# A three-layer block on eight cores: wider mask tiles and scale diagonals, halved zero-point rows, and one staging buffer moved to another tile

## The chip, the cores and the metric

The kernel runs on the 8 cores of one Trainium2 chip. Each core takes 1024 of the 8192 tokens and works through the same program; the cores exchange nothing. The metric is the device time of the slowest core, in microseconds.

## The reference

Three linear layers, each behind a layer norm and a residual add:

```python
x = x + 0.5 * ffn(layernorm(x))     # weights qweight * scales + scaled_zeros, groups of 128
x = x + attn(layernorm(x))          # weight * (32x32 block of mask has a nonzero), plus bias
x = x + 0.5 * ffn(layernorm(x))     # the same ffn weights again
```

`x` is 4 x 2048 x 4096, every weight matrix 4096 x 4096. `ffn` dequantizes integer weights with one scale and one zero point for each output and group of 128 inputs. `attn` zeroes each 32 x 32 block of its weight in which the mask sums to 0.

## The kernel before, in words

A core keeps its 1024 tokens in fp32 in SBUF (`R`). A layer is run in two halves of 512 tokens: the half is normalized and transposed into `xnT` (`emit_apply_transpose`), and then 16 rounds (`emit_mm_round`) follow, each for 256 output columns. A round takes its weights in four quarters of 8 k-tiles, each in one of three slabs (`arena`), with 32 matmuls for a quarter (L623), and adds the result into `R` (L664). Engines run their instructions in the written order; order between engines is by semaphores, and each buffer slot is guarded by the count of its last reader.

**The first half of layer 1** makes all weights on the fly. Behind the matmuls of each quarter `emit_dq_quarter` makes the weight quarter that is used three quarters later, 64 in all, three of them ahead of the first round. A weight quarter is two *units* (`oti` 0 and 1) of 128 x 1024 integers. For a unit GpSimd issues the load of a zero-point row (`zrow`, L311, two slots) and of the integers (`qbf`, L322, three slots), both converted by the DMA. It is then worked in two halves `h`: VectorE makes four scaled diagonals (`diag`, L341), TensorE does one matmul with the zero row (L357) and four with the diagonals (L362) into one of three PSUM banks, ScalarE copies the bank into the slab (L384). SyncE writes the finished slab to `scr_f` in DRAM (L391), from which all later ffn rounds load it.

**Mask sums** stand at the end of each of these 16 rounds (`emit_mask_work`): SyncE loads int8 tiles of the mask into two buffers `mb` (L409), VectorE sums each over blocks of 32 (L433), and when a row of 128 x 4096 is done, TensorE folds it into `psBM` (L446). SyncE has them behind the slab write of the round's last quarter, VectorE behind the `R` add, TensorE ahead of the next round's matmuls. The first load of a batch is issued at the end of the batch before.

**Between the halves** (`emit_bm_finalize`) 32 steps expand the block mask: ScalarE's queue loads a selector `sp` (L487), TensorE multiplies (L499), VectorE copies out (L508).

**The second half of layer 1** loads its weights from `scr_f` (L595), and in the same rounds the masked attention weights are made (`emit_attn_q`): 9 chunks of 128 x 1024 behind the matmuls of each of 14 rounds, 2 in the next. GpSimd loads a chunk into `wtb` (L525), VectorE expands the mask (L538) and multiplies (L542), SyncE writes it to `scr_a` (L548). The load of a chunk waits for the write of the chunk that had its slot. The slab loads of the next round stand behind these writes in SyncE's queue. The other four halves only load slabs and multiply.

Of the kernel before, what the change touches and what calls it, by code (L numbers as in the profile page):

```python
# [38 lines left out]
def build_nc():  # L39
    nc = bass.Bass("TRN2", target_bir_lowering=False)  # L40
# [71 lines left out]
    idn_load = [0]  # L112
# [22 lines left out]
    wr_a_guard = [0, 0, 0]  # L135
    mult_done = {}
    m_load = {}
    m_red = [0] * 256
    s1_done = [0] * 32
    bm_mm = [0] * 32  # L140
    n_mask_emitted = [0]
# [155 lines left out]
    def emit_dq_quarter(qidx, scl_gate):  # L297
# [5 lines left out]
        if True:  # L303
            for oti in range(2):
                ot = 2 * og + oti
                zslot = z_rr[0] % 2
                z_rr[0] += 1

                def f_gpz(g, og=og, ihq=ihq, oti=oti, ot=ot, zslot=zslot):
                    W(g, "g", eT, zrow_guard[zslot])  # L310
                    sZr[zslot].dma(g.dma_start(  # L311
                        out=zrow[zslot][:],
                        in_=zr[ot:ot + 1, 1024 * ihq:1024 * (ihq + 1)]))
                    zrow_load[(og, ihq, oti)] = (zslot, sZr[zslot].n)
# [12 lines left out]
                blk.gpsimd(f_gp)  # L327

                for h in range(2):
                    dslot = d_rr[0] % 2  # L330
                    d_rr[0] += 1
                    col = 32 * ot + 8 * ihq + 4 * h

                    def f_dv(v, col=col, dslot=dslot, scl_gate=scl_gate):
                        W(v, "v", sScl, scl_gate)
                        W(v, "v", sCst, idn_load[0])
                        W(v, "v", eT, diag_guard[dslot])
                        dst = diag4[dslot].rearrange("p (a b) -> p a b", b=128)
                        in0 = bass.AP(idnh_sb, 0, [[128, 128], [0, 4], [1, 128]])
                        in1 = bass.AP(scl_sb, col, [[1024, 128], [1, 4], [0, 128]])  # L340
                        diag_ready[dslot] = (eV, eV.inc(v.tensor_tensor(  # L341
                            dst, in0, in1, ALU.mult)))
                    blk.vector(f_dv)
                    dready = diag_ready[dslot]

                    b = dqb[0] % 3
                    dqb[0] += 1

                    def f_t(t_, og=og, ihq=ihq, oti=oti, h=h, b=b, qslot=qslot,
                            dslot=dslot, dready=dready):  # L350
                        zslot, zval = zrow_load[(og, ihq, oti)]
# [5 lines left out]
                        t_.matmul(psDQ[:, 512 * b:512 * (b + 1)], halfc[:],  # L357
                                  zrow[zslot][0:1, 512 * h:512 * (h + 1)],
                                  start=True, stop=False)
                        ins = None  # L360
                        for j in range(4):
                            ins = t_.matmul(  # L362
                                psDQ[:, 512 * b + 128 * j:512 * b + 128 * (j + 1)],
                                qbf[qslot][:, 512 * h + 128 * j:512 * h + 128 * (j + 1)],
                                diag4[dslot][:, 128 * j:128 * (j + 1)],
                                start=False, stop=(j == 3))
                        dq_mm[(og, ihq, oti, h)] = eT.inc(ins)
                        diag_guard[dslot] = eT.n
                        if h == 1:
                            qbf_guard[qslot] = eT.n  # L370
                            zrow_guard[zslot] = eT.n
                    blk.tensor(f_t)

                    slot = (4 * og + ihq) % 3

                    def f_ev(s, og=og, ihq=ihq, oti=oti, h=h, b=b, slot=slot):
                        W(s, "a", eT, dq_mm[(og, ihq, oti, h)])
                        W(s, "a", eT, slab_guard[slot])
                        W(s, "a", sWr3[slot], wr3_guard[slot])
                        dst = bass.AP(arena[slot], 1024 * h + 128 * oti,  # L380
                                      [[2048, 128], [256, 4], [1, 128]])
                        srcp = psDQ[:, 512 * b:512 * (b + 1)].rearrange(
                            "p (a c) -> p a c", a=4)
                        dq_free[b] = (eA, eA.inc(s.activation(dst, srcp, AF.Identity)))  # L384
                    blk.scalar(f_ev)
            arena_rdy[(og, ihq)] = eA.n
            slot = (4 * og + ihq) % 3

            def f_wr(s, og=og, ihq=ihq, slot=slot):
                W(s, "s", eA, arena_rdy[(og, ihq)])  # L390
                sWr3[slot].dma(s.dma_start(  # L391
                    out=bass.AP(scr_f, og * 128 * 8192 + 2048 * ihq,
                                [[8192, 128], [1, 2048]]),
                    in_=arena[slot][:]))
                wr3_guard[slot] = sWr3[slot].n
                wr_f[(og, ihq)] = (slot, sWr3[slot].n)
            blk.sync(f_wr)

    def emit_mask_load_one():
        blk = BLK()  # L400
        m = n_mask_emitted[0]
        nt, c = m // 8, m % 8
        slot = m % 2

        def f(eng, m=m, nt=nt, c=c, slot=slot):
            if m - 2 >= 0:
# [1 line left out]
            q = sMb[slot]  # L408
            q.dma(eng.dma_start(out=mbuf[slot][:],  # L409
                                in_=mask[128 * nt:128 * (nt + 1),  # L410
                                         512 * c:512 * (c + 1)]))
            m_load[m] = (q, q.n)
        blk.sync(f)
        n_mask_emitted[0] += 1

    def emit_mask_work(nmax):
        blk = BLK()
        nmax = min(nmax, 256)
        while n_red_emitted[0] < nmax:
            while n_mask_emitted[0] < min(n_red_emitted[0] + 2, 256):  # L420
                emit_mask_load_one()
            m = n_red_emitted[0]
            nt, c = m // 8, m % 8
            slot = m % 2

            def f(v, m=m, nt=nt, c=c, slot=slot):
# [4 lines left out]
                with nc.allow_low_precision(  # L431
                        reason="mask 0/1 block sums <=32, exact in bf16"):
                    ins = v.tensor_reduce(  # L433
                        S1[nt % 2][:, 16 * c:16 * (c + 1)],
                        mbuf[slot].rearrange("p (a b) -> p a b", b=32),
                        axis=AX.X, op=ALU.add)
                m_red[m] = eV.inc(ins)
                if c == 7:
                    s1_done[nt] = eV.n
            blk.vector(f)  # L440

            if c == 7:
# [10 lines left out]
    def emit_bm_finalize():  # L453
# [22 lines left out]
        bmT_done = eV.n  # L476

        for kt in range(32):
            pslot = 0

            def f_ld(s, kt=kt, pslot=pslot):
                W(s, "a", eT, scope_guard.get("dq_all", 0))
                W(s, "a", eV, scope_guard.get("dq_allv", 0))
                W(s, "a", eV, scope_guard.get("mask_all", 0))
                if kt >= 1:
                    W(s, "a", eT, selp_mm[kt - 1])
                sSelp[pslot].dma(s.dma_start(out=selp2[pslot][:],  # L487
                                             in_=selpad_d[:, 128 * kt:128 * (kt + 1)]))
                selp_ld[kt] = sSelp[pslot].n
# [182 lines left out]
    DQL = 2  # L672

    stM = ExitStack()
    mbuf = [stM.enter_context(nc.sbuf_tensor(f"mb{i}", [128, 512], mybir.dt.int8)) for i in range(2)]

    with nc.Block() as blk:
        holder["blk"] = blk
        scl_ready = emit_init()
        for t in range(8):  # L680
# [162 lines left out]
```

How the kernel before makes its waits and increments, by code:

```python
    def dma(self, instr):  # L28
        instr.then_inc(self.h, 16)
        self.n += 16
        return self.n
# [1 line left out]
    def inc(self, instr):  # L33
        instr.then_inc(self.h, 1)
        self.n += 1
        return self.n
# [66 lines left out]
    def W(eng, key, sem, val):  # L103
        if val is None or val <= 0:
            return
        k = (key, id(sem))
        if val > hwm.get(k, 0):
            eng.wait_ge(sem.h, val)
            hwm[k] = val
```

## Time and profile before

| | us |
|---|---|
| median of 2 runs (3278.28 to 3281.2) | 3279.74 |
| the profiled execution, its own time | 3265.93 |
| its span on the slowest core (core 3) | 3264.4 |
| first half of layer 1, rounds (about) | 190 to 1160 |
| transposes and mask expansion (about) | 1160 to 1269 |
| second half of layer 1 (about) | 1269 to 2056 |
| layers 2 and 3 (about) | 2056 to 3264 |

TensorE is busy for 1801.4 us (55% of the span), VectorE for 904.1 us (28%), ScalarE for 679.0 us (21%), GpSimd for 207.5 us (6%). Busy time is an average over stages with different limits; what a change is worth is read from the waits of its stage.

### The profile page before, as it was taken

Reading aid. Unit: us, or ns where it says so; the run is one execution under the profiler, and the core shown is the slowest. Engines: PE = TensorE matmul, PEld = TensorE weight load, DVE = VectorE, ACT = ScalarE, POOL = GpSimd, SP = SyncE. Lnnn points to the kernel's source line nnn. Section 1 sums busy time; section 2 is a strip of 40 time slices with the busy share of each in tenths; the row PEclk is TensorE's granted clock in tenths of the full one; section 3 lists DMA queues with packets and bytes.
Section 4 is the critical chain, followed back from the end, with each engine's and each line's share of the span. In section 5 each row is a group of like instructions: output and inputs, shape, how many; then the busy total and the mean of one; then the engine's idle time right before and its main releaser. Section 6 shows DMA issues by size and latency. Waiting matters only on the chain.

```text
span 3264.4 us, 37329 instructions; the slowest of 8 cores (3235.2 to 3264.4 us)
## 1 busy us (share of the span) xinstructions
PE 1801.4 (55%) x14785; PEld 1434.2 (44%) x14785; DVE 904.1 (28%) x1476; ACT 679.0 (21%) x656; POOL 207.5 (6%) x392
## 2 busy tenths in 40 slices
PE   0245535535534522233332424599876978997987
PEld 0133323323323311222231313488765856886876
DVE  1543333333333331233333232300122222002000
ACT  0554534544544420000000000400210022003000
POOL 0011111111111000000000010000000000000000
PEclk9987767767767756566666756699988988997998
DMA  7123322332332222656555565155333533552566
GB/s 219 40 61 81 96 83 79 95 84 74 100 85 74 72 36 60 123 116 140 123 132 129 130 138 126 33 145 147 111 91 89 144 91 97 143 145 76 143 226 194
DMA packets 159306, 356.51 MB, mean 109 GB/s; under 512 B 25712, under 2 KB 58656, under 8 KB 157088
## 3 DMA queue, kind: packets, MB, share of 16 engines
q1 hardware_dynamic: 89712, 193.11, 18.7%
q0 software_dynamic: 41200, 67.68, 12.3%
q10 hardware_dynamic: 28224, 93.34, 10.0%
q8 instruction: 121, 1.98, 0.3%
q14 instruction: 49, 0.40, 0.1%
HBM read 304.27 MB, written 83.89 MB: 119 GB/s over the span
## 4 chain that ended last, share of the span: by engine, by line
PE 48%; DMA 23%; DVE 10%; ACT 9%; issue 7%; another core or an unknown queue 2%; SPq 0%; DVEq 0%; ACTq 0%; POOL 0%; POOLq 0%
PE psMM L623 42%; DMA mb<-mask 8%; DMA wtb<-wt_t 4%; DMA slab<-scr_f 4%; ACT L384 4%; DMA scr_a<-wtb 4%; DVE S L433 3%; ACT slab L384 2%; DVE stats L216 2%; PE psDQ L279 2%; ACT xnb L264 2%; DMA sp<-selpad 2%; DVE wtb L542 2%; PE psMM L632 1%
## 5 line engine op out<-in xcount | busy, mean ns | idle before, releaser
L623 PE MATMUL psMM<-slab,xnT 128*128 128x256 bf16 x12288 | 1475.1, 285 | 566.9 <-DMA slab<-scr_f 527.5
L623 PEld LDWEIGHTS psMM<-slab,xnT 128*128 128x128 bf16 x12288 | 1246.5, 102 | 777.4 <-issue 586.7
L664 DVE TENSOR_TENSOR R<-R,psMM 128x512 f32<-128x512 f32 x192 | 123.3, 683 | 1227.8 <-PE psMM L632 1227.8
L384 ACT ACT_TABLE_LOAD x256 | 328.4, 1283 | 484.5 <-PE psDQ L362 480.4
L245 ACT ACT_TABLE_LOAD x24 | 30.8, 1283 | 1260.3 <-DVE mv L238 1260.3
L341 DVE TENSOR_TENSOR diag<-idnh_sb,scl_sb 128x512 bf16<-128x512 bf16 x256 | 172.7, 691 | 335.0 <-PE psDQ L362 335.0
L446 PE MATMUL psBM<-S,nbsel_sb 128*128 128x128 bf16 x32 | 8.5, 265 | 442.3 <-DVE S L433 442.3
L433 DVE TENSOR_REDUCE S<-mb 128x16 bf16<-128x512 int8 x256 | 171.2, 684 | 280.3 <-DMA mb<-mask 279.3
L357 PE MATMUL psDQ<-zrow,halfc 1*128 1x512 bf16 x256 | 99.5, 389 | 201.0 <-DVE diag L341 145.6
L446 PEld LDWEIGHTS psBM<-S,nbsel_sb 128*128 128x128 bf16 x32 | 3.3, 104 | 447.3 <-issue 447.3
L279 PE MATMUL psDQ<-idn_sb,xnb 128*128 128x128 bf16 x768 | 95.5, 303 | 164.2 <-ACT xnb L264 134.0
L264 ACT ACT_TABLE_LOAD x48 | 61.6, 1283 | 560.7 <-PE psMM L623 458.7
L279 PEld LDWEIGHTS psDQ<-idn_sb,xnb 128*128 128x128 bf16 x768 | 73.0, 136 | 186.4 <-issue 186.4
L384 ACT ACTIVATE slab<-psDQ 128x512 bf16<-128x512 f32 x256 | 152.8, 597 | 2.9
L292 DVE CAST xnT<-psDQ 128x512 bf16<-128x512 f32 x192 | 119.3, 684 | 116.9 <-PE psDQ L279 116.9
L542 DVE TENSOR_TENSOR wtb<-wtb,bexp 128x1024 bf16<-128x1024 bf16 x128 | 88.6, 692 | 193.1 <-DMA wtb<-wt_t 184.6
L216 DVE BATCH_NORM_STATS2 stats<-R 128x6 f32<-128x512 f32 x192 | 116.3, 678 | 60.7 <-DMA R<-x_in 60.2
L357 PEld LDWEIGHTS psDQ<-zrow,halfc 1*128 1x128 bf16 x256 | 23.3, 91 | 237.4 <-issue 230.8
L525 POOL DMA_DIRECT2D wtb<-wt_t x128 | 70.7, 553 | 846.0 <-DMA scr_a<-wtb 770.4
L311 POOL DMA_DIRECT2D zrow<-zr x128 | 63.5, 496 | 949.5 <-PE psDQ L362 905.4
L362 PE MATMUL psDQ<-diag,qbf 128*128 128x128 bf16 x1024 | 104.6, 226 | 0.0
L264 ACT ACTIVATE xnb<-R,nmi,istd 128x2048 bf16<-128x2048 f32 x48 | 100.5, 2093 | 0.6
(29 smaller groups left out, 357.4 us busy)
## 6 DMA issues: line engine op xcount, KB each, us to landing
slab<-scr_f SPq DMA_DIRECT2D x96, 512.0 KB, 4.5
slab<-scr_f ACTq DMA_DIRECT2D x96, 512.0 KB, 4.1
qbf<-qw POOLq DMA_DIRECT2D x128, 256.0 KB, 3.5
scr_f<-slab SPq DMA_DIRECT2D x64, 512.0 KB, 2.8
wtb<-wt_t POOLq DMA_DIRECT2D x128, 256.0 KB, 5.5
scr_a<-wtb SPq DMA_DIRECT2D x128, 256.0 KB, 3.2
slab<-scr_a SPq DMA_DIRECT2D x64, 512.0 KB, 4.0
slab<-scr_a ACTq DMA_DIRECT2D x64, 512.0 KB, 4.1
```

The costliest lines, as they stand in the source:

```text
L216: eV.inc(v.bn_stats(stats6[:, lane + 6 * c: lane + 6 * c + 6], bass.AP(R, t * D + 512 * c, [[8 * D, 128], [1, 512]])))
L264: apply_done[t] = eA.inc(s.activation(xb[:], bass.AP(R, t * D + 2048 * kh, [[8 * D, 128], [1, 2048]]), AF.Identity, scale=istd[:, t:t + 1] ...
L279: ins = t_.matmul(psDQ[:, 512 * b + 128 * j:512 * b + 128 * (j + 1)], xb[:, 128 * (4 * kq + j):128 * (4 * kq + j + 1)], idn_sb[:], start=T ...
L292: dq_free[b] = (eV, eV.inc(v.tensor_copy(dst, src)))
L341: diag_ready[dslot] = (eV, eV.inc(v.tensor_tensor(dst, in0, in1, ALU.mult)))
L357: t_.matmul(psDQ[:, 512 * b:512 * (b + 1)], halfc[:], zrow[zslot][0:1, 512 * h:512 * (h + 1)], start=True, stop=False)
L362: ins = t_.matmul(psDQ[:, 512 * b + 128 * j:512 * b + 128 * (j + 1)], qbf[qslot][:, 512 * h + 128 * j:512 * h + 128 * (j + 1)], diag4[dslo ...
L384: dq_free[b] = (eA, eA.inc(s.activation(dst, srcp, AF.Identity)))
L433: ins = v.tensor_reduce(S1[nt % 2][:, 16 * c:16 * (c + 1)], mbuf[slot].rearrange("p (a b) -> p a b", b=32), axis=AX.X, op=ALU.add)
L542: mult_done[ch] = eV.inc(v.tensor_tensor(wtb[wslot][:], wtb[wslot][:], bexp[0][:], ALU.mult))
L623: ins = t_.matmul(psMM[:, 1024 * pg + 256 * tb:1024 * pg + 256 * (tb + 1)], xnT[:, 512 * kt + 128 * tb:512 * kt + 128 * (tb + 1)], arena[s ...
L664: eV.inc(v.tensor_tensor(dst, dst, src, ALU.add))
```

## The change

Five edits, all of one kind: the same SBUF space cut in another way.

- `zrow`: the two slots hold 512 elements, half a unit's row, so a unit takes both slots, with one load for each half `h`. A slot is free when the unit before has done the same half.
- `diag`: one VectorE instruction makes the eight diagonals of a unit (128 x 1024) in place of two that make four each; still two slots.
- Mask tiles are 128 x 1024 in place of 128 x 512: 128 loads and sums in place of 256, still in two buffers.
- `sp` gets a second slot.
- `wtb` has two slots in place of three.

```diff
-                def f_gpz(g, og=og, ihq=ihq, oti=oti, ot=ot, zslot=zslot):
-                    W(g, "g", eT, zrow_guard[zslot])
-                    sZr[zslot].dma(g.dma_start(
-                        out=zrow[zslot][:],
-                        in_=zr[ot:ot + 1, 1024 * ihq:1024 * (ihq + 1)]))
+                def f_gpz(g, og=og, ihq=ihq, oti=oti, ot=ot):
+                    for h in range(2):
+                        zslot = z_rr[0] % 2
+                        z_rr[0] += 1
+                        W(g, "g", eT, zrow_guard[zslot])
+                        sZr[zslot].dma(g.dma_start(
+                            out=zrow[zslot][:],
+                            in_=zr[ot:ot + 1, 1024 * ihq + 512 * h:
+                                   1024 * ihq + 512 * (h + 1)]))
...
-                        in0 = bass.AP(idnh_sb, 0, [[128, 128], [0, 4], [1, 128]])
-                        in1 = bass.AP(scl_sb, col, [[1024, 128], [1, 4], [0, 128]])
+                    in0 = bass.AP(idnh_sb, 0, [[128, 128], [0, 8], [1, 128]])
+                    in1 = bass.AP(scl_sb, col0, [[1024, 128], [1, 8], [0, 128]])
...
-                        diag_guard[dslot] = eT.n
+                        zrow_guard[zslot] = eT.n
                         if h == 1:
+                            diag_guard[dslot] = eT.n
                             qbf_guard[qslot] = eT.n
-                            zrow_guard[zslot] = eT.n
...
-                                         512 * c:512 * (c + 1)]))
+                                         1024 * c:1024 * (c + 1)]))
...
-            pslot = 0
+            pslot = kt % 2
...
-                if kt >= 1:
-                    W(s, "a", eT, selp_mm[kt - 1])
+                if kt >= 2:
+                    W(s, "a", eT, selp_mm[kt - 2])
...
-            wslot = ch % 3
+            wslot = ch % 2
...
-            emit_mask_work(16 * (og + 1))
+            emit_mask_work(8 * (og + 1))
```

GpSimd's queue in the middle of the first half of layer 1, before; a unit is one `zrow` load and one `qbf` load:

```order
L315 UNCONDITIONAL_BRANCH
L311 DMA zrow0<-zr 1x16x64 [waits eT]
L327 UNCONDITIONAL_BRANCH
L322 DMA qbf1<-qw 128x1024
L315 UNCONDITIONAL_BRANCH
L311 DMA zrow1<-zr 1x16x64 [waits eT]
L327 UNCONDITIONAL_BRANCH
L322 DMA qbf2<-qw 128x1024
```

The same place after the change:

```order
L316 UNCONDITIONAL_BRANCH
L311 DMA zrow0<-zr 1x16x32 [waits eT]
L311 DMA zrow1<-zr 1x16x32 [waits eT]
L328 UNCONDITIONAL_BRANCH
L323 DMA qbf0<-qw 128x1024
L316 UNCONDITIONAL_BRANCH
L311 DMA zrow0<-zr 1x16x32 [waits eT]
L311 DMA zrow1<-zr 1x16x32 [waits eT]
L328 UNCONDITIONAL_BRANCH
L323 DMA qbf1<-qw 128x1024
```

The `qbf` load of a unit now stands behind a load into `zrow1`, whose last reader is the second half of the unit directly before; before, the slot's last reader was two units back.

GpSimd's queue at the start of the attention chunks, before:

```order
L525 DMA wtb0<-wt_t 128x1024 [waits eT,eV]
L530 UNCONDITIONAL_BRANCH
L525 DMA wtb1<-wt_t 128x1024
L530 UNCONDITIONAL_BRANCH
L525 DMA wtb2<-wt_t 128x1024
L530 UNCONDITIONAL_BRANCH
L525 DMA wtb0<-wt_t 128x1024 [waits sWa0]
```

And after:

```order
L526 DMA wtb0<-wt_t 128x1024 [waits eT,eV]
L531 UNCONDITIONAL_BRANCH
L526 DMA wtb1<-wt_t 128x1024
L531 UNCONDITIONAL_BRANCH
L526 DMA wtb0<-wt_t 128x1024 [waits sWa0]
L531 UNCONDITIONAL_BRANCH
L526 DMA wtb1<-wt_t 128x1024 [waits sWa1]
```

The third chunk of a round is no longer loaded ahead; it waits for the write of the first (`sWa0`).

## Rows read from the trace of the kernel before

**Rows 1.** Waits, whole span: who waited for whom, us, times, longest.

```profile
PE psMM L623 <- DMA slab<-scr_f: 527.5, 19, 41.0
PE psBM L446 <- DVE S L433: 442.3, 32, 18.5
PE psDQ L357 <- DMA qbf<-qw: 7.9, 6, 2.3
```

**Rows 2.** Groups by line: count, busy us, mean ns, idle before and its cause.

```profile
L384 ACT ACT_TABLE_LOAD x256 | 328.4, 1283 | 484.5 <-PE psDQ L362 480.4
L384 ACT ACTIVATE slab<-psDQ 128x512 bf16<-128x512 f32 x256 | 152.8, 597 | 2.9
L508 DVE CAST bmsel<-psDQ 128x128 bf16<-128x128 f32 x32 | 9.3, 292 | 62.4 <-PE psDQ L499 62.4
```

**Rows 3.** Timeline of one dequantizing round: start us, us, engine, line, work [idle before <-releaser].

```profile
617.24 5.37 PE L623 MATMUL psMM<-slab,xnT 128*128 128x256 bf16 x32
...
627.92 0.56 POOL L322 DMA_DIRECT2D qbf<-qw  x1
...
631.61 0.37 PE L357 MATMUL psDQ<-zrow,halfc 1*128 1x512 bf16 x1 [1.88 <-DMA qbf<-qw]
...
632.56 0.40 PE L362 MATMUL psDQ<-diag,qbf 128*128 128x128 bf16 x4
...
633.49 0.50 POOL L311 DMA_DIRECT2D zrow<-zr  x1 [3.95 <-PE psDQ L362]
...
634.59 0.58 PE L357 MATMUL psDQ<-zrow,halfc 1*128 1x512 bf16 x1 [0.55 <-ACT slab L384]
...
635.50 4.79 PE L623 MATMUL psMM<-slab,xnT 128*128 128x256 bf16 x32
...
651.15 0.40 PE L362 MATMUL psDQ<-diag,qbf 128*128 128x128 bf16 x4
...
656.80 21.43 SPq L409 DMA_DIRECT2D mb<-mask  x16
659.68 1.28 DVE L433 TENSOR_REDUCE S<-mb 128x16 bf16<-128x512 int8 x2 [7.96 <-DMA mb<-mask]
...
679.39 0.69 DVE L433 TENSOR_REDUCE S<-mb 128x16 bf16<-128x512 int8 x1 [1.56 <-DMA mb<-mask]
```

**Rows 4.** Stretches: busy by engine, then TensorE's granted clock, DMA share, GB/s.

```profile
606.00:617.00 11.00, 0.26 (x1) 0.10 (x1) 5.46 (x9) 0.00 (x0) 0.00 (x0) 0.50 0.16 48
634.00:636.00 2.00, 1.45 (x9) 0.89 (x9) 0.88 (x2) 1.97 (x3) 0.54 (x1) 0.60 0.29 54
```

**Rows 5.** DMA issues: KB each, median us to landing.

```profile
mb<-mask SPq DMA_DIRECT2D x256, 64.0 KB, 1.9
slab<-scr_f SPq DMA_DIRECT2D x96, 512.0 KB, 4.5
```

**Rows 6.** Timeline: first and last step of the three weight quarters ahead of round 1.

```profile
124.85 0.58 PE L357 MATMUL psDQ<-zrow,halfc 1*128 1x512 bf16 x1 [124.85 <-DVE diag L341]
...
148.34 0.60 ACT L384 ACTIVATE slab<-psDQ 128x512 bf16<-128x512 f32 x1
```

**Rows 7.** Timeline: second and last of the 32 mask expansion steps.

```profile
1200.58 0.27 PE L499 MATMUL psDQ<-bmT,sp 128*128 128x128 bf16 x1 [1.96 <-DMA sp<-selpad]
...
1269.26 0.27 PE L499 MATMUL psDQ<-bmT,sp 128*128 128x128 bf16 x1 [1.99 <-DMA sp<-selpad]
```

**Rows 8.** Timeline of the nine attention chunks in one round of the second half.

```profile
1508.57 0.69 DVE L542 TENSOR_TENSOR wtb<-wtb,bexp 128x1024 bf16<-128x1024 bf16 x1 [0.17 <-DVE bexp L538]
...
1511.86 0.53 POOL L525 DMA_DIRECT2D wtb<-wt_t  x1 [23.93 <-DMA scr_a<-wtb]
...
1517.30 0.69 DVE L542 TENSOR_TENSOR wtb<-wtb,bexp 128x1024 bf16<-128x1024 bf16 x1 [3.91 <-DMA wtb<-wt_t]
...
1535.90 0.69 DVE L542 TENSOR_TENSOR wtb<-wtb,bexp 128x1024 bf16<-128x1024 bf16 x1 [3.87 <-DMA wtb<-wt_t]
...
1542.68 15.72 PE L623 MATMUL psMM<-slab,xnT 128*128 128x256 bf16 x128 [36.28 <-DMA slab<-scr_f]
```

More of the change, by code:

```diff
@@ L137, in build_nc @@
     m_load = {}
-    m_red = [0] * 256
+    m_red = [0] * 128
     s1_done = [0] * 32
@@ L327, in emit_dq_quarter, with f_dv @@
                 blk.gpsimd(f_gp)
-                for h in range(2):
[L330 to L338, printed above, removed]
-                        in0 = bass.AP(idnh_sb, 0, [[128, 128], [0, 4], [1, 128]])
-                        in1 = bass.AP(scl_sb, col, [[1024, 128], [1, 4], [0, 128]])
[L341 to L344, printed above, removed]
+                dslot = d_rr[0] % 2
+                d_rr[0] += 1
+                col0 = 32 * ot + 8 * ihq
+                def f_dv(v, col0=col0, dslot=dslot, scl_gate=scl_gate):
+                    W(v, "v", sScl, scl_gate)
+                    W(v, "v", sCst, idn_load[0])
+                    W(v, "v", eT, diag_guard[dslot])
+                    dst = diagB[dslot].rearrange("p (a b) -> p a b", b=128)
+                    in0 = bass.AP(idnh_sb, 0, [[128, 128], [0, 8], [1, 128]])
+                    in1 = bass.AP(scl_sb, col0, [[1024, 128], [1, 8], [0, 128]])
+                    diag_ready[dslot] = (eV, eV.inc(v.tensor_tensor(
+                        dst, in0, in1, ALU.mult)))
+                blk.vector(f_dv)
+                dready = diag_ready[dslot]
+                for h in range(2):
                     b = dqb[0] % 3
@@ L350, in f_t @@
                             dslot=dslot, dready=dready):
-                        zslot, zval = zrow_load[(og, ihq, oti)]
+                        zslot, zval = zrow_load[(og, ihq, oti, h)]
                         W(t_, "t", sQbf[qslot], qbf_load[(og, ihq, oti)])
@@ L357, in f_t @@
                         t_.matmul(psDQ[:, 512 * b:512 * (b + 1)], halfc[:],
-                                  zrow[zslot][0:1, 512 * h:512 * (h + 1)],
+                                  zrow[zslot][0:1, 0:512],
                                   start=True, stop=False)
@@ L401, in emit_mask_load_one @@
         m = n_mask_emitted[0]
-        nt, c = m // 8, m % 8
+        nt, c = m // 4, m % 4
         slot = m % 2
@@ L417, in emit_mask_work @@
         blk = BLK()
-        nmax = min(nmax, 256)
+        nmax = min(nmax, 128)
         while n_red_emitted[0] < nmax:
-            while n_mask_emitted[0] < min(n_red_emitted[0] + 2, 256):
+            while n_mask_emitted[0] < min(n_red_emitted[0] + 2, 128):
                 emit_mask_load_one()
             m = n_red_emitted[0]
-            nt, c = m // 8, m % 8
+            nt, c = m // 4, m % 4
             slot = m % 2
@@ L433, in f @@
                     ins = v.tensor_reduce(
-                        S1[nt % 2][:, 16 * c:16 * (c + 1)],
+                        S1[nt % 2][:, 32 * c:32 * (c + 1)],
                         mbuf[slot].rearrange("p (a b) -> p a b", b=32),
@@ L437, in f @@
                 m_red[m] = eV.inc(ins)
-                if c == 7:
+                if c == 3:
                     s1_done[nt] = eV.n
             blk.vector(f)
-            if c == 7:
+            if c == 3:
                 def f_t(t_, nt=nt):
@@ L674, in build_nc @@
     stM = ExitStack()
-    mbuf = [stM.enter_context(nc.sbuf_tensor(f"mb{i}", [128, 512], mybir.dt.int8)) for i in range(2)]
+    mbuf = [stM.enter_context(nc.sbuf_tensor(f"mb{i}", [128, 1024], mybir.dt.int8)) for i in range(2)]
     with nc.Block() as blk:
@@ L685, in build_nc @@
                for i in range(3)]
-        zrow = [stB.enter_context(nc.sbuf_tensor(f"zrow{i}", [1, 1024], BF16))
+        zrow = [stB.enter_context(nc.sbuf_tensor(f"zrow{i}", [1, 512], BF16))
                 for i in range(2)]
-        diag4 = [stB.enter_context(nc.sbuf_tensor(f"diag{i}", [128, 512], BF16))
+        diagB = [stB.enter_context(nc.sbuf_tensor(f"diag{i}", [128, 1024], BF16))
                  for i in range(2)]
@@ L713, in build_nc @@
         bmsel_sb = stS.enter_context(nc.sbuf_tensor("bmsel", [128, 4096], BF16))
-        selp2 = [stS.enter_context(nc.sbuf_tensor("sp0", [128, 128], BF16))]
+        selp2 = [stS.enter_context(nc.sbuf_tensor(f"sp{i}", [128, 128], BF16))
+                 for i in range(2)]
         stA = ExitStack()
         wtb = [stA.enter_context(nc.sbuf_tensor(f"wtb{i}", [128, 1024], BF16))
-               for i in range(3)]
+               for i in range(2)]
         bexp = [stA.enter_context(nc.sbuf_tensor("bexp0", [128, 1024], BF16))]
@@ L721, in build_nc @@
         xnT_gate = eV.n
-        scope_guard["mask_all"] = m_red[255]
+        scope_guard["mask_all"] = m_red[127]
         emit_bm_finalize()
```

6 lines of the change are left out of this document (2 added, 4 removed).

## The prediction, made before the changed kernel was run

> **What bounds the kernel now.** I read the stretches by stage first, then the waits, then one round of each stage in the timeline. TensorE is busy 55% of the span, so the answer lies in what it waits for. The two large waits are on slabs from `scr_f` (527.5 us) and on the mask sums (442.3 us in 32 waits) [rows 1]. Each belongs to a serial chain, and all five edits touch such a chain or its cover.
>
> In a dequantizing round the matmuls and weight quarters run from 617.24 to 651.55 us, 34.3 us. ScalarE then finishes its evictions, because each takes 1.28 us of table load and 0.60 us of copy [rows 2], four to a quarter. SyncE, queued behind them, issues the mask loads at 656.80. The last sum ends at 680.08, so the mask part takes 23.3 us, with TensorE idle [rows 3]. The waits of TensorE on `qbf` are only 7.9 us in 6 [rows 1]: unit loads are early enough today.
>
> In the second half of layer 1 the 9 chunks come after the round's matmuls and ahead of the next round's slab loads, so their whole length is on the path: the multiply of the first starts at 1508.57 and of the ninth at 1535.90, 27.3 us, and TensorE starts again at 1542.68 after 36.3 us idle [rows 8].
>
> **The change part by part, by the profiled execution (3265.9 us).**
>
> *Zero rows.* A unit's two `zrow` loads now wait for the two halves of the unit directly before, and its `qbf` load is queued behind the second. Thus no unit's integers are on their way before TensorE has finished the previous unit. The price is in three rows: a unit's last matmul group ends at 632.96 (632.56 + 0.40), GpSimd starts the `zrow` load at 633.49, 0.53 us later, and takes 0.50 us; a `qbf` load issued at 627.92 let TensorE start at 631.61, 3.7 us later [rows 3]. Sum: 0.53 + 0.50 + 3.7 = 4.7 us from the end of a unit to the start of the next. Between the units of one quarter nothing covers it, as both stand in a row on TensorE. Between quarters 32 matmuls lie there, which cover it: 4.8 to 5.4 us where they start at a lowered clock [rows 3]. Behind the unit stand those matmuls in TensorE's queue; ScalarE waits too, but has slack now: 3.8 us of evictions for a unit against a period over 6.
>
> The clock adds to that. A unit without waits takes 1.35 us (631.61 to 632.96) [rows 3]. After 11 us with almost no matmul the granted clock is 0.50, and around 635 us, after waits of a few us only, it is 0.60 on average [rows 4], and there the first matmul of a half takes 0.58 us in place of 0.37 [rows 3]. Both are mixtures of the levels 1.2 and 2.4 GHz. I take it that a 4.7 us stop lowers the clock each time. Then the unit behind a stop takes 1.35 x 0.58/0.37 = 2.1 us, and the quarter's matmuls 4.8 us.
>
> The Trainium skill says the same more sharply (TensorE: Matmul & The Clock Gate, "HAM oscillation — how this bites in real kernels"): where each tile's compute is followed by a DMA wait of 3 to 5 us, the array starts every tile at half clock. The 0.50 of the long stop agrees; no row here has a stop of just 4.7 us. Were it not so, a quarter would cost some 0.8 us less.
>
> Round, new: 5.4 first matmuls + 4 x (1.35 + 4.7 + 2.1) + 3 x 4.8 + 0.4 bias = 52.8 us against 34.3: **+18.5**. The tail to the mask loads shrinks: before 656.80 - 651.55 = 5.3 us; now the last two evictions of 1.9 us start as the unit's first half is done, about 1 us before its end, so 2.8 + 0.5 = 3.3: **-2.0**.
>
> *Mask tiles.* From 659.68 to 679.39 two sums and two loads repeat seven times, 2.82 us a pair: one sum of 0.69 us, then 2.1 us of load (median 1.9 to landing) [rows 3, 5]. A sum twice as wide is not in the trace. At least it takes 0.69, at most 1.37. With 0.292 us for 128 columns [rows 2] and 0.69 for 512, a column costs 1.03 ns, which makes 1.2 us; I take that. A 128 KB load takes at least the 1.9 us of 64 KB and at most the 4.5 us of 512 KB [rows 5]; the line between them gives +0.3 to 0.4. Pair: 1.2 + 2.1 + 0.3 = 3.6 us. Eight tiles, the first loaded ahead: 3.2 + 3 x 3.6 + 1.2 = 15.2 us for 23.3: **-8.1** (bounds: 12 and 23 us, so -11 to 0).
>
> A round thus changes by 18.5 - 2.0 - 8.1 = +8.4, and 15 rounds by **+126**. The sixteenth has one quarter (+5.4) and its mask batch alone at its end, two tiles loaded ahead (-9): **-4**. Ahead of the first round stand six units, now 124.85 to 148.94 [rows 6], 24.1 us; new: 1.5 for wider sums and diagonal + 6 x 2.1 + 5 x 4.7 + 2.8 = 40.4: **+16**.
>
> *Diagonals.* 128 instructions of about 1.2 us for 256 of 0.69: less VectorE work, which TensorE's stop for `qbf` now covers. If that cover were gone, the first half of a unit would wait 0.5 us longer. Taken as **0**.
>
> *Selector.* From 1200.58 to 1269.26 are 30 steps of 2.29 us, 2.0 of it waiting for `sp` [rows 7]. With two loads in flight a step takes half: 31 x 1.14 = **-35** (bounds: 0, if the loads do not overlap, to -50). Next to end is the chain of matmul and copy, 0.27 + 0.29 us with their signals.
>
> *`wtb` with two slots.* A slot's cycle is multiply, write to `scr_a`, load. The first chunk's multiply starts at 1508.57, its slot is loaded again from 1511.86, and the fourth chunk starts at 1517.30: 8.73 us [rows 8]. With three slots the ninth starts 2 2/3 cycles after the first, with two exactly four: 4 x 8.73 = 34.9 for 27.3, +7.6 a round, 14 rounds: **+106**. From below 0, if the DMA engines and not the latency set the pace; from above the mean cycle of today's crowded queue, 27.3 x 3/8 = 10.2: 40.9, +13.6 a round, +190. Fewer transfers are in flight, so I stay by the uncrowded first cycle. Behind these waits are the slab loads, and TensorE waits for them.
>
> Sum: 126 - 4 + 16 + 0 - 35 + 106 = **+209**, 3265.9 + 209 = 3475. The median of the runs is 13.8 us above the profiled one, so **3489 us**, 6.4% more.
>
> **The rivals.**
>
> *Two slots are enough for `wtb`.* Then the last term is 0 and the time 3383. For it: today's cycles grow from 8.7 to a mean of 10.2, so the transfers do hinder each other. Against it: the first cycle of a round, with the least traffic, is still 8.7, and the four cycles are in series. The Trainium skill's advice (Trainium Kernel Development and Optimization, "Best Practices") is to double-buffer so that DMA overlaps compute; two slots are that, but here the write back is a third stage. No run here shows it. Chance 0.09.
>
> *The mask stage wins: faster.* If GpSimd's loads stayed ahead of TensorE, only the mask (15 x -8.1, -9), the selector (-35) and `wtb` (+106) remain: -60, 3220; with `wtb` free too 3114. It decides at a growth of about 1 us per weight quarter (60/64). For it: TensorE hardly waits for `qbf` today. Against it: the queue order leaves no load in flight. Chance 0.04.
>
> *Everything latency, all at the low clock.* Cycle 10.2 in `wtb` (+84), and the unit ahead of each stop and the matmuls slower as well (61 times 0.8 to 1.5 us, 50 to 90): 3600 to 3660; half of it 3575. For it: the granted clock falls after small gaps already. Against it: bursts of 7 us and more lie between the stops. Chance 0.12.
>
> **How the numbers follow.** The forecast has 0.75, with 3410 to 3560 as its own range. The range of 3385 to 3590 takes in half of the rival above and the edge of the one below. Within 2%, which is about what a measurement can tell from no change, means under 3345: that needs `wtb` free and the stop shorter than worked out, 0.05. Faster by over 2%: 0.03. Slower by over 2%: 0.92.
>
> **What would show it.** TensorE's waits for `qbf`: from 7.9 us to about 64 x 4.7 = 300. Its waits for mask sums: 442 down to about 300. Round period in the first half up from 63 to 71 us, in the second from 53 to 61. Selector steps of 1.15 us. The forecast is wrong in its largest term if `qbf` waits stay small, and in its second if the ninth chunk starts under 30 us after the first.

## The result and the profile after

The changed kernel takes **1.081 times** the time of the kernel before (95% interval 1.079 to 1.083). Seven of its 12 runs, and with them the median of 3618.6 us, come from executions in which one die ran at a lower clock; the ratio leaves these out, and so do the times given below. The others lie between 3538.6 and 3550.0 us, against 3277.9 at the lowest for the kernel before in the same comparison. The forecast was 3489 us (3385 to 3590): right in sign and inside the range, but short in size. In the profiled executions the loss is 3543.6 - 3265.9 = 277.7 us, where +209 had been worked out.

The waits of the changed kernel's slowest core (core 7), whole span (who waited for whom: us, times, longest):

```profile
POOL zrow L311 <- PE psDQ L363: 1128.8, 193, 123.0
...
PE psMM L624 <- DMA slab<-scr_f: 607.2, 19, 43.3
...
PE psDQ L358 <- DMA qbf<-qw: 337.8, 93, 6.1
...
PE psBM L447 <- DVE S L434: 292.2, 32, 12.6
```

TensorE's wait for `qbf` has grown from 7.9 us to 337.8, the one for the mask sums has shrunk from 442.3 to 292.2, and the one for slabs has grown from 527.5 to 607.2 [rows 1]. GpSimd itself stands still for TensorE in 193 of the 256 `zrow` loads: that is the new wait, and the `qbf` load is queued behind it.

One stretch of a dequantizing round after the change (start us, us, engine, line, work, [idle before <-releaser]):

```profile
600.81 0.37 PE L358 MATMUL psDQ<-zrow,halfc 1*128 1x512 bf16 x1 [0.88 <-DMA qbf<-qw]
...
603.17 0.56 POOL L323 DMA_DIRECT2D qbf<-qw  x1
...
606.73 0.58 PE L358 MATMUL psDQ<-zrow,halfc 1*128 1x512 bf16 x1 [4.57 <-DMA qbf<-qw]
...
608.71 5.13 PE L624 MATMUL psMM<-slab,xnT 128*128 128x256 bf16 x32
...
609.93 0.56 POOL L323 DMA_DIRECT2D qbf<-qw  x1
...
611.80 28.17 SPq L392 DMA_DIRECT2D scr_f<-slab  x3
...
614.69 0.37 PE L358 MATMUL psDQ<-zrow,halfc 1*128 1x512 bf16 x1 [0.84 <-DMA qbf<-qw]
...
628.66 0.37 PE L358 MATMUL psDQ<-zrow,halfc 1*128 1x512 bf16 x1 [0.47 <-DMA qbf<-qw]
...
640.06 13.93 SPq L410 DMA_DIRECT2D mb<-mask  x8
...
654.41 1.22 DVE L434 TENSOR_REDUCE S<-mb 128x32 bf16<-128x1024 int8 x1 [0.82 <-DMA mb<-mask]
...
655.83 5.46 PE L624 MATMUL psMM<-slab,xnT 128*128 128x256 bf16 x32
```

This is the pattern of [rows 3] with the load no longer ahead. The first unit of the quarter starts at 600.81. The next unit's integers are asked for only at 603.17 and TensorE goes on at 606.73, after 4.57 us of standing still. A quarter lasts 13.9 us (600.81 to 614.69, and again to 628.66). The mask part, from 640.06 to the end of its last sum at 655.63, now takes 15.6 us in place of 23.3.

What the stop does to the clock, in stretches of the same round (busy us of PE, PEld, DVE, ACT, POOL, then TensorE's granted clock, DMA share, GB/s):

```profile
602.40:606.70 4.30, 0.00 (x0) 0.00 (x1) 1.09 (x1) 3.01 (x4) 1.17 (x3) 0.79 0.26 61
606.70:609.00 2.30, 2.27 (x12) 1.17 (x13) 0.00 (x0) 1.07 (x1) 0.49 (x1) 0.50 0.00 0
609.00:612.00 3.00, 3.00 (x17) 2.17 (x16) 1.23 (x1) 2.69 (x4) 1.03 (x2) 0.55 0.24 44
612.00:614.60 2.60, 1.84 (x17) 1.40 (x15) 0.00 (x0) 0.00 (x0) 0.00 (x0) 1.00 0.77 245
```

TensorE did nothing in the first of these, and its granted clock fell from 2.4 GHz to 1.2 before that stretch ended (0.79 is the mixture). It stays at 0.50 for the whole next unit and for about the first 3 of the 5.13 us of matmuls behind it (0.55 is the mean of the third stretch), and is back at 1.00 for the rest. The last row also shows a slab write running (245 GB/s) just while the next unit's integers are being loaded. Whether it matters is tested below.

The groups that answer to [rows 2], and the new sizes (count, then busy us, mean ns, idle before and its cause):

```profile
L624 PE MATMUL psMM<-slab,xnT 128*128 128x256 bf16 x12288 | 1536.1, 292 | 649.2 <-DMA slab<-scr_f 607.2 <-DMA slab<-scr_a 35.5 <-DVE xnT L292 6.5
...
L385 ACT ACT_TABLE_LOAD x256 | 328.4, 1283 | 711.4 <-PE psDQ L363 709.1
L341 DVE TENSOR_TENSOR diag<-idnh_sb,scl_sb 128x1024 bf16<-128x1024 bf16 x128 | 155.2, 1223 | 535.0 <-PE psDQ L363 535.0
...
L434 DVE TENSOR_REDUCE S<-mb 128x32 bf16<-128x1024 int8 x128 | 152.9, 1216 | 252.9 <-DMA mb<-mask 252.2
```

ScalarE's table loads cost what they did, but ScalarE now idles 711 us ahead of them. The wide sum takes 1.216 us and the wide diagonals 1.223.

The DMA issues (size, median us to landing):

```profile
qbf<-qw POOLq DMA_DIRECT2D x128, 256.0 KB, 3.4
scr_f<-slab SPq DMA_DIRECT2D x64, 512.0 KB, 3.6
wtb<-wt_t POOLq DMA_DIRECT2D x128, 256.0 KB, 4.6
...
mb<-mask SPq DMA_DIRECT2D x128, 128.0 KB, 2.1
```

A mask tile twice as large lands after 2.1 us in place of 1.9 [rows 5].

The attention chunks of one round of the second half, and the matmuls behind them (columns as above):

```profile
1475.66 0.69 DVE L543 TENSOR_TENSOR wtb<-wtb,bexp 128x1024 bf16<-128x1024 bf16 x1 [0.17 <-DVE bexp L539]
...
1483.28 0.69 DVE L543 TENSOR_TENSOR wtb<-wtb,bexp 128x1024 bf16<-128x1024 bf16 x1 [4.47 <-DMA wtb<-wt_t]
...
1506.46 0.69 DVE L543 TENSOR_TENSOR wtb<-wtb,bexp 128x1024 bf16<-128x1024 bf16 x1 [3.72 <-DMA wtb<-wt_t]
...
1515.11 1.23 PE L624 MATMUL psMM<-slab,xnT 128*128 128x256 bf16 x5 [41.62 <-DMA slab<-scr_f]
```

First to ninth chunk is 30.8 us in place of 27.3, and TensorE stands 41.6 us in place of 36.3 [rows 8]. Two later rounds had 32.2 and 33.4 us.

By stages, on core 3 of both profiled executions:

| stage | before, us | after, us | change | worked out |
|---|---|---|---|---|
| to the last fold of the mask sums | 1160.4 | 1384.1 | +224 | +138 |
| mask expansion, to the second half's matmuls | 109 | 75 | -34 | -35 |
| second half of layer 1, to the start of its last round | 770 | 857 | +87 | +106 |
| the rest | 1224.6 | 1224.5 | 0 | 0 |
| span | 3264.4 | 3540.2 | +276 | +209 |

So the gap lies in the first stage (86 us more than worked out), and the `wtb` term gives 19 of it back.

### The profile page after: what moved, and what is told of

The parts are those of the page before. It is cut to its first block, busy times and chain, and to the rows that moved or that the text cites. A ratio compares the mean times of both kernels' runs of the same rounds, so it can differ in the third digit from the quotient of the medians.

```text
span 3542.1 us, 36832 instructions; the slowest of 8 cores (3523.5 to 3542.1 us)
## 1 busy us (share of the span) xinstructions
PE 1911.9 (54%) x14785; PEld 1482.8 (42%) x14785; DVE 869.5 (25%) x1220; ACT 679.0 (19%) x656; POOL 266.1 (8%) x520
## 4 chain that ended last, share of the span: by engine, by line
PE 46%; DMA 29%; DVE 8%; issue 8%; ACT 4%; another core or an unknown queue 2%; POOL 2%; SPq 0%; DVEq 0%; ACTq 0%; POOLq 0%
PE psMM L624 38%; DMA qbf<-qw 9%; DMA wtb<-wt_t 7%; DMA mb<-mask 4%; DMA scr_a<-wtb 4%; DMA slab<-scr_f 4%; PE psDQ L358 2%; PE psDQ L363 2%; DVE S L434 2%; DVE stats L216 2%; PE psDQ L279 2%; ACT xnb L264 2%; POOL zrow L311 2%; PE psMM L633 1%
## 5 line engine op out<-in xcount | busy, mean ns | idle before, releaser
L624 PE MATMUL psMM<-slab,xnT 128*128 128x256 bf16 x12288 | 1536.1, 292 | 649.2 <-DMA slab<-scr_f 607.2
L624 PEld LDWEIGHTS psMM<-slab,xnT 128*128 128x128 bf16 x12288 | 1279.9, 105 | 889.4 <-issue 668.9
L358 PE MATMUL psDQ<-zrow,halfc 1*128 1x512 bf16 x256 | 125.9, 492 | 470.2 <-DMA qbf<-qw 337.8
L341 DVE TENSOR_TENSOR diag<-idnh_sb,scl_sb 128x1024 bf16<-128x1024 bf16 x128 | 155.2, 1223 | 535.0 <-PE psDQ L363 535.0
L245 ACT ACT_TABLE_LOAD x24 | 30.8, 1283 | 1301.9 <-DVE mv L238 1301.9
L434 DVE TENSOR_REDUCE S<-mb 128x32 bf16<-128x1024 int8 x128 | 152.9, 1216 | 252.9 <-DMA mb<-mask 252.2
L311 POOL DMA_DIRECT2D zrow<-zr x256 | 125.4, 490 | 1138.9 <-PE psDQ L363 1128.8
L264 ACT ACT_TABLE_LOAD x48 | 61.6, 1283 | 554.1 <-PE psMM L624 457.5
L447 PE MATMUL psBM<-S,nbsel_sb 128*128 128x128 bf16 x32 | 8.4, 264 | 292.2 <-DVE S L434 292.2
L363 PE MATMUL psDQ<-diag,qbf 128*128 128x128 bf16 x1024 | 130.0, 266 | 0.0
L363 PEld LDWEIGHTS psDQ<-diag,qbf 128*128 128x128 bf16 x1024 | 73.5, 114 | 87.4 <-issue 87.4
```

Of the source, the lines that this page charges most:

```text
L264: apply_done[t] = eA.inc(s.activation(xb[:], bass.AP(R, t * D + 2048 * kh, [[8 * D, 128], [1, 2048]]), AF.Identity, scale=istd[:, t:t + 1] ...
L311: sZr[zslot].dma(g.dma_start(out=zrow[zslot][:], in_=zr[ot:ot + 1, 1024 * ihq + 512 * h: 1024 * ihq + 512 * (h + 1)]))
L341: diag_ready[dslot] = (eV, eV.inc(v.tensor_tensor(dst, in0, in1, ALU.mult)))
L358: t_.matmul(psDQ[:, 512 * b:512 * (b + 1)], halfc[:], zrow[zslot][0:1, 0:512], start=True, stop=False)
L363: ins = t_.matmul(psDQ[:, 512 * b + 128 * j:512 * b + 128 * (j + 1)], qbf[qslot][:, 512 * h + 128 * j:512 * h + 128 * (j + 1)], diagB[dslo ...
L434: ins = v.tensor_reduce(S1[nt % 2][:, 32 * c:32 * (c + 1)], mbuf[slot].rearrange("p (a b) -> p a b", b=32), axis=AX.X, op=ALU.add)
```

## The experiments

The theory to test: the loss is the `qbf` load queued behind a `zrow` wait that reaches only one unit back, plus the missing third `wtb` slot; mask tiles and selector are gains. The rivals: two `wtb` slots are enough; more and smaller zero-row loads, or the wide diagonals, are the cost. First each edit alone on the kernel before.

**The mask tiles alone.**

```diff
-                                         512 * c:512 * (c + 1)]))
+                                         1024 * c:1024 * (c + 1)]))
...
-            emit_mask_work(16 * (og + 1))
+            emit_mask_work(8 * (og + 1))
```

> The kernel before with the wide mask tiles alone. My account: the mask part of a round falls from 23.3 us to about 15.6 us (as in the trace of the changed kernel), 16 times, so some -125 us: about 3155 us. Rival (the pace of the mask part is set by bytes, so wider tiles only make each load longer): no gain, 3280 us.

Measured: 3149.2 to 3156.2 us, ratio 0.959 (0.952 to 0.966). Its waits:

```profile
PE psBM L446 <- DVE S L433: 317.7, 32, 14.7
```

TensorE's wait for mask sums falls from 442.3 us [rows 1] to 317.7, which is 125 of the 128 us gained (3149.2 against 3277.2 us at the lowest for the kernel before). A load takes almost the same time at both sizes (1.9 and 2.1 us for 64 and 128 KB), so half as many serial loads are the gain.

**Two slots for `wtb` alone.**

```diff
-            wslot = ch % 3
+            wslot = ch % 2
```

> The kernel before with two wtb slots alone. My account (three steps of a slot in series: multiply, write, load): the ninth chunk starts 31 to 35 us after the first in place of 26 to 27, +5 to +8 us in each of 14 rounds, so 3350 to 3385 us. Rival (two slots are enough, the DMA engines set the pace): the same 26 to 27 us and 3280 us.

Measured: 3363.4 and 3370.0 us, ratio 1.024 (1.014 to 1.034); +86 us at the lowest. Its waits:

```profile
DVE wtb L542 <- DMA wtb<-wt_t: 298.6, 96, 7.0
```

VectorE's wait for `wtb` was 184.6 us before. The second-half stage on core 3 lasts 855 us, 85 more than before. The rival that two slots are enough (no change) has fallen.

**A second selector slot alone.** There was no room for it beside three `wtb` slots, so it lies in `S1[0]`, a mask-sum buffer that is dead after the last fold; that adds a wait for the fold ahead of the selector loads.

```diff
-            pslot = 0
+            pslot = kt % 2
...
+                W(s, "a", eT, bm_mm[31])
+                if kt >= 2:
+                    W(s, "a", eT, selp_mm[kt - 2])
```

> The kernel before with the second selector slot alone; with three wtb slots there is no room for it, so it lies in a buffer of the mask sums (S1) that is dead by then. My account: 31 steps of 2.29 us become 1.15 us, -35 us, 3245 us. Rival (the selector loads do not overlap): 3280 us.

Only one time can be compared, 3252.6 us, against 3277.2 at the lowest for the kernel before (-25), so there is no interval. The trace gives the term without it: on core 3, from the last fold to the second half's matmuls, it is 73.8 us in place of 109.0, -35. The wait that is left on the slowest core:

```profile
PE psDQ L500 <- DMA sp<-selpad: 18.1, 14, 1.7
```

**Halved zero rows alone**, the `zrow` edits of the diff.

> The kernel before with the halved zero rows alone, narrow diagonals and narrow mask tiles kept. My account: this is the whole loss of the first stage. A weight quarter takes 13.9 us as in the changed kernel for 8.5, 61 times, and the six units ahead of round 1 cost +16: some +330 to +360 us, 3610 to 3640 us; TensorE waits some 340 us for qbf. Rival (the loss needs the wide diagonals or mask tiles as well, this edit alone is hidden behind ScalarE's evictions, which take 7.5 us a quarter): under 3350 us.

Measured: 3605.6, 3605.7, 3611.4 and 3656.8 us, ratio 1.101 (1.090 to 1.112), 328 us over the kernel before at the lowest. Its waits, from the execution of 3656.8 us:

```profile
PE psDQ L358 <- DMA qbf<-qw: 319.5, 69, 6.3
```

The same wait as in the changed kernel, and without the wide diagonals. The four single edits add up to -128 + 86 - 25 + 328 = +261 at the lowest times (the selector by its one time); together they cost 3538.6 - 3277.9 = +261. That the two agree to a microsecond is luck: the times of the kernel before alone spread from 3265.9 to 3310.8 us. The traces bear it out with less noise. TensorE's last fold of the mask sums, mean of the eight cores, comes at 1159.1 us before, at 1046.7 with the mask tiles alone (-112), at 1493.4 with the zero rows alone (+334), and at 1379.9 in the changed kernel: +221, where the two add up to +222. The edits hardly interact, and nothing is left for the diagonals.

**The diagonals undone in the changed kernel** (two instructions of 128 x 512 for a unit again).

> The changed kernel with the narrow diagonals back (two instructions for a unit). My account: diagonals are made while TensorE waits for qbf, so no difference to the changed kernel: 3535 to 3560 us. Rival (fewer, longer VectorE instructions pay or cost something): at least 20 us off on either side.

Measured: 3556.3 and 3557.9 us, ratio 1.085 (1.075 to 1.095). The interval holds the changed kernel's 1.081, but is 1% wide on each side. The traces are sharper: the last fold comes at 1379.3 us (mean of the eight cores), 0.6 us from the changed kernel's 1379.9. The diagonals cost nothing, as taken (0).

**Four zero-row slots of 512**, with the diagonals narrow again to make room. As many zero-row loads as in the changed kernel, but a slot's last reader is again two units back.

```diff
-                        zslot = z_rr[0] % 2
+                        zslot = z_rr[0] % 4
```

> The changed kernel with narrow diagonals and four zero-row slots of 512, so as many loads as in the changed kernel, but a look-ahead of two units as before. My account (the look-ahead is the cost, not the number of loads): the other edits remain, -129 +85 -26 by the runs of each alone, so 3278 - 70 = about 3210 us. Rival (the 128 added loads at 0.49 us on GpSimd and their latency cost time by themselves): 3280 us or more.

Measured: 3214.3 to 3227.0 us, ratio 0.982 (0.975 to 0.989), 324 us below the changed kernel. Its waits:

```profile
PE psDQ L358 <- DMA qbf<-qw: 18.6, 16, 3.0
```

This parts the two readings of the zero rows. The number of loads is unchanged and the cost is gone: what counted was how far back GpSimd's wait reached. The last fold comes at 1052.4 us (mean of the eight cores), 6 us later than with the mask tiles alone, so the added loads cost that at most.

**The `qbf` load issued ahead of the two `zrow` loads** in the changed kernel; GpSimd's two steps swap places and nothing else changes.

> The changed kernel, but GpSimd issues a unit's qbf load ahead of its two zero-row loads. It then waits only for the second last unit, and the zero rows (1.7 us to landing) alone are late. My account: the stop between the units of a quarter falls from 4.6 us to about 2 us and the matmuls cover the other: a quarter of about 10 us in place of 13.9, so 3545 - 250 - 13: 3265 to 3310 us. Rival (the late zero row is what TensorE waits for, the integers only come last by the profile): 3500 us or more.

Measured: 3302.5, 3309.5 and 3322.2 us, ratio 1.010 (1.002 to 1.018), so 236 of the 328 us come back by the order of three instructions. Its waits:

```profile
PE psDQ L358 <- DMA zrow<-zr: 152.4, 70, 5.8
```

The timeline of one of its quarters:

```profile
651.64 0.37 PE L358 MATMUL psDQ<-zrow,halfc 1*128 1x512 bf16 x1 [1.95 <-DMA zrow<-zr]
...
652.79 0.37 PE L358 MATMUL psDQ<-zrow,halfc 1*128 1x512 bf16 x1 [0.45 <-DMA zrow<-zr]
...
653.32 5.32 PE L624 MATMUL psMM<-slab,xnT 128*128 128x256 bf16 x32
```

TensorE no longer waits for integers at all, only for the 1 KB rows: 1.95 + 0.45 us a quarter in place of 4.6. The quarter is 10.25 us long here (648.33 to 658.58). The middle of the three times is at the upper end of the expected range and the highest is 12 us above it; the rows show the mechanism as expected.

**Why the stage lost more than worked out: a try with the slab writes.** The last stretch above shows a slab write on top of the load behind the matmuls. In this kernel three of four slab writes are held until TensorE has done the first half of the second unit of the next quarter.

```diff
+                    if oti == 1 and h == 0 and held:
+                        held.pop()(dq_mm[(og, ihq, 1, 0)])
...
-            def f_wr(s, og=og, ihq=ihq, slot=slot):
+            def f_wr(s, og=og, ihq=ihq, slot=slot, val=0):
+                W(s, "s", eT, val)
```

> The changed kernel, but three of four slab writes to scr_f are held back until the next quarter's second unit has begun. Today such a write starts 2 us after the qbf load that follows the quarter, and that load takes 4.8 us until TensorE starts, where the other one takes 3.6 us. My account (the two transfers share the DMA engines): the quarters whose writes are held lose 1.1 us, 45 times, so 3545 - 50 = 3495 us. Rival (that load is late because of the matmuls beside it or its place, not the write): 3545 us.

Measured: 3542.0, 3557.4, 3572.1 and 3579.5 us, ratio 1.087 (1.078 to 1.096): no gain, where some 45 us had been expected. Nor do the traces show one: the last fold comes at 1380.4 us (mean of the eight cores), against 1379.9. Its timeline on the slowest core, core 5:

```profile
602.87 5.32 PE L633 MATMUL psMM<-slab,xnT 128*128 128x256 bf16 x32
...
604.08 0.56 POOL L325 DMA_DIRECT2D qbf<-qw  x1
...
608.25 0.37 PE L360 MATMUL psDQ<-zrow,halfc 1*128 1x512 bf16 x1
...
610.61 0.56 POOL L325 DMA_DIRECT2D qbf<-qw  x1
...
614.71 0.58 PE L360 MATMUL psDQ<-zrow,halfc 1*128 1x512 bf16 x1 [5.11 <-DMA qbf<-qw]
...
615.96 33.13 SPq L397 DMA_DIRECT2D scr_f<-slab  x4
...
638.14 0.56 POOL L325 DMA_DIRECT2D qbf<-qw  x1
...
643.69 0.58 PE L360 MATMUL psDQ<-zrow,halfc 1*128 1x512 bf16 x1 [6.56 <-DMA qbf<-qw]
```

A held write is issued at 615.96, 0.1 us after the first half of the second unit, and so 2 us ahead of the load behind the matmuls; the next ones are issued at 629.27 and 644.95. Beside the loads that nothing covers there is no write. All the same these take 4.10 us (610.61 to 614.71) and 5.55 us (638.14 to 643.69) here, where the changed kernel's row has 3.56 (603.17 to 606.73).

The expectation had gone wrong at its start: it read the 4.8 us of the load behind the matmuls from core 7 of the changed kernel and took it for all cores. The wait for `qbf` on core 2 of the same execution:

```profile
PE psDQ L358 <- DMA qbf<-qw: 320.9, 69, 5.4
```

Core 7 has 93 such waits, core 2 and four others have 69. In the rounds, the load behind the matmuls leaves TensorE waiting 27 times on core 7 (29.8 us), 8 and 11 times on cores 3 and 1, and 3 times on the other five. The write is beside that load on every core, 1.9 us after its issue. Yet the load lands after 4.2 us on core 7 and after 3.2 to 3.7 on the others (medians), where the loads that nothing covers have 3.1 to 3.3.

So the write by itself does not explain the late load, and there were 12.7 us a core to win (mean), not 45. With the writes held 7.8 us of these waits are left, while the uncovered loads take 0.1 us longer from issue to TensorE (3.81 for 3.72, means of all cores). What makes the loads of one core slow in one execution (core 7 here, core 5 with the writes held) is open.

**The clock.** In the changed kernel, 32 matmuls of 256 columns with results that nobody reads are put into the next free PSUM bank behind the first unit of a quarter, where TensorE would stand still.

```diff
+                            if oti == 0:
+                                bn = dqb[0] % 3
+                                W(t_, "t", dq_free[bn][0], dq_free[bn][1])
+                                for _ in range(32):
+                                    t_.matmul(psDQ[:, 512 * bn:512 * bn + 256],
+                                              idn_sb[:], nbsel_sb[:],
+                                              start=True, stop=True)
```

> The changed kernel with 32 idle matmuls of 256 columns (into a free PSUM bank, results unused) behind each unit that stands before the uncovered stop, so that TensorE is busy for some 3.4 of its 4.6 us. My account (the stop lowers the granted clock, the second unit then takes 2.0 us for 1.35 and the quarter's matmuls 5.4 for 3.7): the second unit gains 0.65 us, but the wait behind the matmuls grows by what they gain, since the next load ends at the same time after the unit: -0.7 us in each of 61 quarters, -45 us, about 3500 us, with L624 well below its 1536 us busy. Rival (the clock does not follow the stop, or the added matmuls delay the unit): 3545 us or more.

Measured: 3481.6 to 3485.5 us, ratio 1.058 (1.054 to 1.063): 57 us less than the changed kernel at the lowest, with 281 us of added matmuls on TensorE. One quarter's matmuls in its timeline:

```profile
602.59 3.66 PE L631 MATMUL psMM<-slab,xnT 128*128 128x256 bf16 x32
```

The group of all such matmuls (count, busy us, mean ns, idle before and its causes):

```profile
L631 PE MATMUL psMM<-slab,xnT 128*128 128x256 bf16 x12288 | 1455.1, 283 | 651.0 <-DMA slab<-scr_f 611.0 <-DMA slab<-scr_a 33.5 <-DVE xnT L292 6.5
```

32 matmuls take 3.66 us here, 5.13 in the changed kernel; the group is 81 us shorter. The second unit of a quarter takes 1.35 to 1.50 us by the means of the cores, for 2.19, and the last fold comes at 1309.8 us in place of 1379.9 (mean of the eight cores). The lowered clock behind each stop is thus a price of its own, 57 us by the times and 70 by the last fold, that the wait rows do not hold: they count only the standing still.

**The two gains without the losses:** the kernel before with the wide mask tiles and the second selector slot in `S1[0]`; zero rows, diagonals and `wtb` as before.

> The kernel before with the two edits that gain: wide mask tiles and a second selector slot (in the dead S1 buffer), zero rows of 1024, narrow diagonals and three wtb slots kept. If the edits are independent: 3278 - 129 - 26 = about 3123 us, 4.7% under the kernel before. Rival (the edits share a gain): above 3145 us.

Measured: 3129.8 to 3144.1 us, ratio 0.952 (0.950 to 0.955). It beats both kernels. Its waits:

```profile
PE psBM L446 <- DVE S L433: 332.1, 32, 15.7
...
PE psDQ L500 <- DMA sp<-selpad: 22.2, 15, 1.9
```

It is 152 us below the kernel before at the lowest of the same comparison (3281.8), near the sum of the single edits (-128 - 25 = -153).

## Why the prediction was right, and where it was short

**Zero rows: the mechanism held, the size was under.** The stop was put at 4.7 us. It is 4.57 in the row shown and 4.66 in the mean of core 7's 61, 4.64 to 5.00 by core, from the same three parts (0.5 to GpSimd, 0.5 for a load's issue, 3.56 to TensorE in the row). That the clock falls in a stop this short was an assumption; the granted clock of 0.50 behind it and the kernel with filler matmuls show it. Here the trace agrees with the Trainium skill (TensorE: Matmul & The Clock Gate, "HAM oscillation — how this bites in real kernels"), which has the array start every tile at half clock after waits of this length.

The stage is 86 us over its term. The new round is (1337.27 - 205.72) / 15 = 75.4 us on average, the old (1113.23 - 189.40) / 15 = 61.6; these are the starts of the first and the sixteenth round:

```profile
205.72 1.65 PE L624 MATMUL psMM<-slab,xnT 128*128 128x256 bf16 x7 [1.21 <-DVE xnT L292]
...
1337.27 1.06 PE L624 MATMUL psMM<-slab,xnT 128*128 128x256 bf16 x4
```

So a round grew by 13.8 us, not 8.4; 5.4 over, 82 us in 15 rounds. Where these are:

- 1.4 of the 5.4: the sum was made against one round of 63.0 us, and the average round had 61.6. TensorE's mean wait for a batch of mask sums was 442.3/16 = 27.6 us [rows 1], in the sampled round about 28.5. The error is in the step "a round now": a sampled round was multiplied by 15 without being held against (last - first) / 15. The mask tiles alone showed it too: -112 us at the last fold for -130 worked out.
- 3.6: the three stretches a round in which matmuls lie over a load. The sum had 3 x 4.8 + 0.4 = 14.8 us for them, and on core 7 they take 3 x 6.14 = 18.4. The step "the quarter's matmuls 4.8 us" took a group from [rows 3] that starts at a clock just recovering; behind a 4.7 us stop the mean of core 7's groups is 5.4 us. And the step "between quarters 32 matmuls lie there, which cover it" was not quite so: 614.69 and 628.66 still wait 0.84 and 0.47 us. On the other cores, by their means, there is less of such waiting and the matmuls are slower, 5.5 to 5.8 us, so that the stretch takes 5.6 to 6.1 us on every core. Why the same stretch divides differently from core to core is open.
- The rest, some 0.4: the unit behind the stop takes 2.19 us for 2.1, and tail and mask part together 18.7 us for 18.5.

**Ahead of the first round** +16 was worked out, and the first round starts at 205.7 in place of 189.4 (+16.3).

**Mask tiles: right.** The sum was taken as 1.2 us and is 1.216; the load's +0.3 to 0.4 is +0.2 in the medians; the mask part was put at 15.2 us and is 15.6.

**Diagonals: 0, right.** **Selector: -35 worked out, -34 and -35 measured.** The third and the last of the 32 steps after the change:

```profile
1421.64 0.27 PE L500 MATMUL psDQ<-bmT,sp 128*128 128x128 bf16 x1 [1.75 <-DMA sp<-selpad]
...
1456.04 0.27 PE L500 MATMUL psDQ<-bmT,sp 128*128 128x128 bf16 x1 [1.71 <-DMA sp<-selpad]
```

29 steps in 34.4 us are 1.19 each, half of 2.29 [rows 7].

**`wtb`: right mechanism, 19 us too much.** "Exactly four cycles" held: the third chunk starts at 1483.28, one cycle of 7.6 us after the first, the ninth after four. The term that was too large is the cycle: the step took today's first cycle of 8.73 us, and with two slots the mean cycle of a round is 7.7 to 8.4. First to ninth is 30.8 to 33.4 us for 34.9. The `wtb` load's median to landing fell from 5.5 to 4.6 us; that fewer transfers in flight are the reason is likely, but no run parts it from others.

**The signs of failure named ahead** came out thus: `qbf` waits 338 us (300 expected), mask-sum waits 292 (300), ninth chunk over 30 us after the first. The rival "the mask stage wins" failed at its own point: its threshold was 1 us of growth in a weight quarter, and the growth was over 4. The rival "all at the low clock" had the right kind of error in it: it added 0.8 to 1.5 us to each of 61 quarters, and a covered stretch takes 1.2 us more than the sum had on core 7. But the unit ahead of the stop ran at full clock (1.36 us), and the `wtb` cycle was not 10.2 us. That the range held the result owes something to luck: the first stage came out 86 us over its term and `wtb` 19 under.

## What to carry to other kernels

A buffer's slots are not only space: count how far back the wait of each load reaches, and what else stands behind it in the same in-order queue. Two slots of half the size still look like double buffering, but they took the look-ahead from the 256 KB loads to save room on rows of 2 KB, and cost 10%. Four small slots gave all of it back, and the big load issued first 236 of 328 us. Where load, work and write back follow each other on one buffer, a third slot was worth 86 us here, while the second slot for a chain of short loads could be had in a buffer that was dead by then. In working such a sum out, check the sampled round against the stage's length divided by its rounds. And before a rest is explained from rows of the slowest core, see whether the other cores have these rows too: they were as slow without them.

## What the runs showed of the hardware

A stop of 4.6 us costs more than itself: the unit behind it ran at a granted clock of 0.50 (0.58 and 0.61 us for 0.37 and 0.40), and the matmuls behind that took 5.4 to 5.8 us by the means of the cores, in place of 3.66.

A 256 KB load by GpSimd took 3.72 us from issue to its reader with nothing covering it (mean of 61 on each of eight cores, 3.62 to 3.98 by core). With a 512 KB slab write of SyncE issued 1.9 us behind it, it landed after 4.2 us on one core and 3.2 to 3.7 on seven (medians), for 3.1 to 3.3 without.

Near the end some cores were granted a clock that is neither of the two levels. A stretch of the changed kernel on core 7 (busy us of PE, PEld, DVE, ACT, POOL, granted clock, DMA share, GB/s):

```profile
3464.00:3481.00 17.00, 17.00 (x130) 13.82 (x128) 1.28 (x2) 0.00 (x0) 0.00 (x0) 0.81 0.44 124
```

The same stretch on core 5:

```profile
3464.00:3481.00 17.00, 17.00 (x155) 14.50 (x153) 2.24 (x4) 0.00 (x0) 0.00 (x0) 1.00 0.50 136
```

Both were busy all the time, and in 17 us core 7 did 130 matmuls and core 5 did 155, on the same die. The Trainium skill (TensorE: Matmul & The Clock Gate, "Part 1: The HAM clock gate (the "warmup" mystery)") tells of such a clock as a current limit that takes the whole die; the value agrees, but cores 4 and 5 stood at 1.00 while cores 6 and 7 had 0.81. Core 3, which did not have it in this stretch, ends within 2 us of core 7, so it does not explain the result.
